# An attention and feed-forward block on one core: reordering the first group's start and the last chunks' end

## The diff under test

In the third unit of the first group (u = 2) the row minima of its first sequence stand in front of the reciprocal left from the unit before, and ScalarE makes the high parts of the next keys and queries before it copies the first pair's output. The fifth pair's weights are split by GpSimd before the group begins, with a semaphore of their own. In the feed-forward step of chunk 14 the residual of chunk 13 is added before the last low part of chunk 15.

```diff
@@ -166,7 +166,8 @@
         mask_zero, mask_drawn, masks_ready = sem("mask_zero"), sem("mask_drawn"), sem("masks_ready")
         w12_hi_ready, w12_ready = sem("w12_hi_ready"), sem("w12_ready")
         wqk_hi_ready, wq_scaled, wqk_ready = sem("wqk_hi_ready"), sem("wq_scaled"), sem("wqk_ready")
-        wqk_mid_hi, wqk_late_hi, wqk_late = sem("wqk_mid_hi"), sem("wqk_late_hi"), sem("wqk_late")
+        wqk_mid_hi, wqk_mid = sem("wqk_mid_hi"), sem("wqk_mid")
+        wqk_late_hi, wqk_late = sem("wqk_late_hi"), sem("wqk_late")
         w_first_hi, w_first_ready = sem("w_first_hi"), sem("w_first_ready")
         wv_hi_ready, wv_ready = sem("wv_hi_ready"), sem("wv_ready")
         wo_hi_ready, wo_ready = sem("wo_hi_ready"), sem("wo_ready")
@@ -356,7 +357,8 @@
             load_x(2, RAW_GROUP, x_rest_in)
             sp.wait_ge(w_first_ready, 1)
             sp.wait_ge(wqk_ready, 2)
-            sp.wait_ge(wqk_late, 2)
+            sp.wait_ge(wqk_mid, 1)
+            sp.wait_ge(wqk_late, 1)
             sp.wait_ge(wv_ready, 2)
             load_x(RAW_GROUP, GROUPS, x_tail_in)
 
@@ -511,6 +513,19 @@
                                    qk_of(w_hi[:, W_G:W_V], m, first, end))
                 last.then_inc(wqk_ready, 1)
 
+            def wqk_mid_parts(first, end):
+
+                pool.wait_ge(wq_scaled, 2)
+                for m in range(2):
+                    last = pool.tensor_scalar(qk_of(w_hi[:, W_G:W_V], m, first, end), qk_of(w_raw, m, first, end), 1.0, 1.0,
+                                              ALU.mult, ALU.mult)
+                last.then_inc(wqk_mid_hi, 1)
+                pool.wait_ge(wqk_mid_hi, 1)
+                for m in range(2):
+                    last = lo_part(qk_of(w_lo[:, W_G:W_V], m, first, end), qk_of(w_raw, m, first, end),
+                                   qk_of(w_hi[:, W_G:W_V], m, first, end))
+                last.then_inc(wqk_mid, 1)
+
             def wq_scale(first, end):
                 a = qk_of(w_raw, 0, first, end)
                 pool.tensor_scalar(a, a, -SCALE, 1.0, ALU.mult, ALU.mult).then_inc(wq_scaled, 1)
@@ -526,6 +541,7 @@
             wqk_low(0)
             wq_scale(2, PAIRS)
             wqk_low(1)
+            wqk_mid_parts(*QK_PIECES[2])
             group(0, first=True)
             with pool.Fori(1, GROUPS - 1) as it:
                 group(it)
@@ -750,8 +766,10 @@
                 before, p = pair_before(it, u, 1)
                 if first and u in (0, 1):
                     pe.wait_ge(wqk_ready, u + 1)
-                if first and u in (3, 4):
-                    pe.wait_ge(wqk_late, u - 2)
+                if first and u == 3:
+                    pe.wait_ge(wqk_mid, 1)
+                if first and u == 4:
+                    pe.wait_ge(wqk_late, 1)
                 if not (last and u == PAIRS - 1):
                     run(("k", *pair_after(it, u)))
                     run(("q", *pair_after(it, u)))
@@ -979,11 +997,13 @@
                         probs_t_out(n * 2 - 2 + hd, hd)
                 else:
                     exponentials(n * 2, 2 * u)
-                if not (first and u < 2):
-                    values_out(n - 2, (u - 2) % PAIRS, first and u == 2)
+                if not (first and u < 3):
+                    values_out(n - 2, (u - 2) % PAIRS, False)
                 if not (last and u == PAIRS - 1 or first and u < 2):
                     evacuate(("k", *pair_after(it, u)))
                     evacuate(("q", *pair_after(it, u)))
+                if first and u == 2:
+                    values_out(n - 2, 0, True)
                 if last and u == PAIRS - 1:
                     f_xnt_out(1, 1)
                 for b in range(2):
@@ -1224,13 +1244,18 @@
                 if left >= 4:
                     dve.wait_ge(f_xn, c + 3)
                     moments(c + 4, c + 3, f_stats, f_mv)
+                if left == 1:
+                    f_residual(c - 1)
                 if left:
                     f_g_out(c + 1, 3)
-                f_residual(c - 1)
+                if left != 1:
+                    f_residual(c - 1)
 
             def unit(it, u, first, last):
                 n = it * PAIRS + u
                 row_maxima(n * 2, 2 * u, first)
+                if first and u == 2:
+                    reciprocals(n * 2 - 1, 2 * u - 1)
                 if first and u == 0:
                     dve.wait_ge(wq_scaled, 2)
                     wqk_high(*QK_PIECES[1]).then_inc(wqk_hi_ready, 1)
@@ -1280,10 +1305,8 @@
                     reciprocals(n * 2, 2 * u)
                     normal_x(1, 1, rstd_ready, xn_ready)
                     dve.wait_ge(x_rest_in, 16)
-                reciprocals(n * 2 + 1, 2 * u + 1)
-                if first and u == 2:
-                    wqk_high(*QK_PIECES[2]).then_inc(wqk_mid_hi, 1)
-                    wqk_late_low(wqk_mid_hi, *QK_PIECES[2])
+                else:
+                    reciprocals(n * 2 + 1, 2 * u + 1)
                 if first and u == 3:
                     wqk_late_low(wqk_late_hi, *QK_PIECES[3])
 
```

## The computation

```python
x = x + attn(layernorm(x))      # 32 sequences of 256 tokens, 128 features
x = x + ffn(layernorm(x))       # 128 -> 512, gelu, 512 -> 128

def attn(x):
    h = silu(x @ W1.T + b1) @ W2.T + b2
    q, k, v = split(h @ Wg.T + bg)            # 16 heads of 64
    dots = q @ k.T * 64 ** -0.5
    dots = where(j >= i + 64, -inf, dots)     # query i, key j
    return (softmax(dots) @ v) @ Wo.T + bo
```

## Where the time went without the edit

| | |
|---|---|
| time, median of 3 runs | 1143.32 us (1143.23 to 1143.61) |
| the profiled execution's own time | 1143.71 us |
| its span | 1141.8 us |
| TensorE busy | 1132.6 us, 99% |
| ScalarE busy | 1017.0 us, 89% |
| VectorE busy | 902.4 us, 79% |
| GpSimd busy | 858.9 us, 75% |
| chain that ended last | TensorE 94%, ScalarE 3%, VectorE 2% |

### Profiler output for the unedited kernel

How to read it: one execution, slowest core, us unless ns; L and a number is a source line. 1 busy time by engine, 2 the same in 40 slices (tenths; PEclk the granted TensorE clock), 3 DMA queues, 4 the chain that set the end, 5 groups by cost and what they waited for, 6 DMA issues and landing times.

```text
span 1141.8 us, 32975 instructions
## 1 busy us (share of the span) xinstructions
PE 1132.6 (99%) x9553; PEld 933.9 (82%) x9553; DVE 902.4 (79%) x3537; ACT 1017.0 (89%) x3076; POOL 858.9 (75%) x1691
## 2 busy tenths in 40 slices
PE   8999999999999999999999999999999999999998
PEld 7788888888888888888888888888888888877887
DVE  8877787778778778777787777877777787887996
ACT  7988898888989898888989888988899898989997
POOL 5997978778787878788887878788787878784220
PEclk9999999999999999999999999999999999999999
DMA  6200000000000000000000000000000000000111
GB/s 190 57 2 3 2 0 0 0 0 0 0 0 0 0 0 0 0 0 0 0 0 0 0 0 0 0 0 0 0 0 0 0 0 0 1 2 10 38 45 56
DMA packets 13123, 11.58 MB, mean 10 GB/s; under 512 B 673, under 2 KB 10401, under 8 KB 13089
## 3 DMA queue, kind: packets, MB, share of 16 engines
q1 hardware_dynamic: 13088, 11.16, 3.3%
HBM read 6.96 MB, written 4.19 MB: 10 GB/s over the span
## 4 chain that ended last, share of the span: by engine, by line
PE 94%; ACT 3%; DVE 2%; issue 0%; DVEq 0%
PE bank L669 18%; PE bank L636 17%; PE bank L214 15%; PE bank L650 14%; PE bank L215 13%; PE bank L216 13%; ACT work L888 1%; PE bank L646 1%; DVE work L1123 1%; PE bank L677 1%; PE bank L601 1%; PE bank L566 1%; PE bank L701 1%; PE bank L783 0%; ACT k_hi L879 0%
## 5 line engine op out<-in xcount | busy, mean ns | idle before, releaser
L888 ACT ACTIVATE work<-work,row_min 128x192 f32<-128x192 f32 (+1 forms) x1024 | 485.1, 478 | 104.2 <-DVE row_min L1123 103.4
L410 POOL TENSOR_SCALAR work<-work,inv_sum 128x256 f32<-128x256 f32 (+2 forms) x1024 | 439.1, 443 | 134.7 <-DVE inv_sum L1132 132.9
L1123 DVE CUSTOM_DVE_ANT_0 work<-bank,mask 128x192 f32<-128x192 f32 (+1 forms) x512 | 169.5, 387 | 78.1 <-PE bank L636 75.0
L669 PE MATMUL bank<-work,v 128*64 128x256 f32 (+1 forms) x2048 | 222.0, 359 | 0.0
L650 PE MATMUL bank<-ident,work 128*128 128x128 f32 x1536 | 202.5, 272 | 0.0
L888 ACT ACTIVATION_READ_ACCUMULATOR work<-work,row_min 128x1 f32 x1024 | 197.2, 193 | 0.0
L650 PEld LDWEIGHTS bank<-ident,work 128*128 128x128 f32 x1536 | 178.8, 140 | 15.1
L669 PEld LDWEIGHTS bank<-work,v 128*64 128x64 f32 x2048 | 135.7, 136 | 59.8 <-issue 0.7
L420 POOL TENSOR_TENSOR o_lo<-o_f,o_hi 128x512 fp32r<-128x512 f32 x128 | 165.7, 1294 | 10.7
L1123 DVE CUSTOM_DVE_ANT_0 work<-bank,mask_turned 128x192 f32<-128x192 f32 (+1 forms) x512 | 168.6, 386 | 0.0
L636 PE MATMUL bank<-k_hi,q_hi 64*128 64x192 f32 (+1 forms) x1024 | 156.5, 301 | 1.5 <-DVE q_lo L1094 0.7
(11 more groups left out here) (151 smaller groups left out, 2498.2 us busy)
## 6 DMA issues: line engine op xcount, KB each, us to landing
out<-x_all SPq DMA_DIRECT2D x15, 256.0 KB, 2.3
x_all<-in_wgt SPq DMA_DIRECT2D x2, 448.0 KB, 4.9
x_all<-in_wgt SPq DMA_DIRECT2D x2, 256.0 KB, 4.2
late_raw<-in_wot SPq DMA_DIRECT2D x1, 512.0 KB, 6.3
late_raw<-in_fw SPq DMA_DIRECT2D x2, 256.0 KB, 6.8
x_all<-in_x SPq DMA_DIRECT2D x2, 128.0 KB, 2.2
x_all<-in_x SPq DMA_DIRECT2D x1, 256.0 KB, 6.4
out<-x_all SPq DMA_DIRECT2D x2, 128.0 KB, 1.9
```

Source lines behind the costliest of these rows:

```text
L410: last = pool.tensor_scalar(a, a, scale, 1.0, ALU.mult, ALU.mult)
L669: last = pe.matmul(dst, v[:, 2 * b + j, head:head + HEAD_DIM], src, start=j == 0, stop=j == 1)
L888: last = act.activation(a, a, ACT.Exp, bias=row_min[:, s % 4, n:n + 1], scale=-1.0, accum_out=row_sum[:, s % 4, n:n + 1])
L1123: last = dve.tensor_tensor_reduce(out=probs[:, s % 4, PROBS_OFF[hd][i]:PROBS_OFF[hd][i] + KEYS[i]], in0=s_ps[s % 2][hd][:, M_OFF[i]:M_OFF[ ...
```

## A guess before measuring

TensorE, 99% busy, was taken to set the loop's time; 1.3 to 1.4 us from the first group plus 0.75 us at the end make about 2.1 us of 1143.32. Likeliest 1141.2 us, 8 in 10 for 1140.6 to 1142.5 us.

## Timing with the edit

About level: a run takes 0.19% less time than it did.

The changed kernel takes 1141.26 us in the median of 19 runs (1141.09 to 1141.64), against 1143.35 us for the kernel before in the same runs (1143.22 to 1143.73). That is 2.09 us or 0.18% less; the ratio is 0.9981 with a 95% interval of 0.9974 to 0.9988.

The account below looks back on a forecast made before the run.

Parts of the forecast that it names:

- a change within 0.2%: Whole kernel: a time within 0.2% of before, chance 0.55; faster by over 0.2% had 0.42, slower 0.03.
- The end: Last chunks: with the residual in an earlier VectorE gap, TensorE's 0.72 us wait goes and about 0.75 us are won.
- The first group's size: First group before about 61 us: 1.41 us go on ScalarE, 1.3 on TensorE; 1.3 to 1.4 us counted.
- The keys: First group, third unit: keys no longer wait behind the 0.67 us output copy; no separate gain was given.
- The sum: Whole kernel: 1.3 to 1.4 us plus 0.75 us, about 2.1 us of 1143.32, or 0.18%.
- The minima and the weights: First group, ScalarE: minima ahead of the reciprocal remove most of 0.59 us; weights off VectorE remove 0.82 us.
- The split: GpSimd, before its first scaling: the fifth pair's weights take 1.8 us and fit barely into 1.92 us idle.
- the strongest way to the other side: First group: GpSimd, late from its first scaling, delays every unit's transposes; ends at 1143.9 us, no chance of its own.
- The late reciprocal: First group: it delays one GpSimd scaling by some 0.2 us, which TensorE's next transposes may feel.

## Review

### Why the prediction was right, and where its steps were not

It forecast 1141.2 us, 2.1 us less than before, and the kernel took 1141.26 us, 2.09 us less than 1143.35 us. It gave 0.55 to a change within 0.2%, and it is 0.18%. That it came so close is in part luck, as two of its sizes were off in opposite directions.

**The main cause.** TensorE waited for other engines in two places of the first group and in one at the end, and three of the four moves take those waits away. Made alone, the residual of chunk 13 moved up took 0.89 us off the median of the kernel before, the fifth pair's weights on GpSimd 1.01 us, and the third unit's minima ahead of the reciprocal 0.64 us. Each of these ratios has an interval that reaches a little past 1.000, but the traces bear them out. In them a lead is how much earlier than in the kernel before TensorE comes to a point of its queue, counted from the same matmul of the second unit. The residual alone won 0.89 us at the end; the weights alone had a lead of 0.93 us at the scores of the first group's seventh unit, and the minima alone 0.60 us. With the whole change the lead there is 1.34 us; with the 0.89 us of the end that makes 2.23 us, 0.14 us off the measured difference. At the transposes of the end itself the trace has a lead of 2.39 us; the interval of the ratio, 0.9974 to 0.9988, covers all of these, and no run tells them apart.

**The end.** The step was that TensorE would go on at once where it had waited 0.72 us for a residual queued behind a low part, worth 0.75 us. The mechanism is right; the term was sized a little low, at 0.89 us measured. The stretch from the low part before to the transposes shrank from 3.28 to 2.39 us. The 0.72 us count from the modelled end of the matmul ahead; from its start to that of the transposes it was 1.01 us (1135.58 to 1136.59) and is 0.12 us (1133.99 to 1134.11).

**The first group's size.** The step was 1.3 to 1.4 us, bounded by TensorE's two waits of 0.7 and 0.6 us. It came out at 1.34 us, but by two misses that cancel: the two waits gave 1.65 us (0.83 and 0.82 us) and the lead grew to 1.73 us, then 0.35 us were given back at the sixth unit's scores.

**The keys.** The step that failed was to name the keys ahead of the output copy among the gains. The sum, which adds up ScalarE's waits for minima of 0.59 and 0.82 us, has no term for them, so the forecast time did not suffer. With this move alone the kernel took 1143.41 us against 1143.32 us. TensorE's first wait shrank by 0.58 us, and its next one, for the turned input's low part, grew from 0.6 to 0.9 us. ScalarE did the same work in another order, so its last exponential of the unit, and VectorE's work behind it, came no sooner: the next reciprocal stood 14.23 us from a fixed matmul in both kernels. Beside the minima the keys added 0.12 us at the first wait and 0.01 us at the seventh unit. In these kernels the fifth pair's weights stood on VectorE behind that reciprocal. In the whole change they do not, and the lead of 0.83 us at the first wait is carried on to the second, where it is 1.65 us (with the weights moved alone, 0.00 and 0.80 us). So the keys may be worth some 0.1 us there; no run has the minima and the weights without the keys, and that stays open.

**The minima and the weights.** These steps were right: ScalarE's waits of 0.59 and 0.82 us went. The minima shorten ScalarE's idle time, not only its order, and kept 0.60 us; the weights kept 0.93 us.

**GpSimd.** The split was estimated at 1.8 us in an idle stretch of 1.92 us; the two halves took 0.56 and 0.88 us, and GpSimd still waited 0.44 us before its first scaling. So the strongest way to the other side, GpSimd late from its first scaling on and giving back more than is won, did not come about. The late reciprocal was to cost some 0.2 us at the next transposes, and TensorE waits 0.2 us for GpSimd there. What the prediction did not see lies further on: once TensorE, ScalarE and VectorE ran ahead, GpSimd, busy for 8.83 of the 9 us from 36 to 45 us, did not keep up, and its subtraction overlapped VectorE's split of the last weights by 0.40 us. That took 1.28 us instead of 0.99 us, and ScalarE's wait for the minima behind it grew from 0.72 to 1.01 us. With the whole change and GpSimd's split of the feed-forward weights put one to two units later the overlap was gone, VectorE's split took 1.00 us, and the lead at the sixth unit's scores was 1.67 us instead of 1.38 us. So that is where 0.3 us of the first group's gain went. That kernel took 1140.58 us, 0.68 us less than the changed one.

### What to carry to other kernels

A reordering within one engine's queue was worth something here where it filled a wait of that engine (the minima, 0.60 us kept); where it only let one consumer go ahead of another (the keys alone, 0.58 us won and 0.02 us kept), the next release in the queue came no sooner. So follow the queue to its next release before counting a gain. Where an engine waits for a short operation queued behind a long wait, as for the residual here, a slot ahead of that wait can be worth the whole wait: VectorE was idle in that slot, and 0.89 us were won. After a change that lets three engines run ahead, look at the fourth: an engine that was off the path and nearly full can become the one that gives the gain back.

### What the runs showed of the hardware

VectorE's subtractions of two SBUF operands depended on what GpSimd did at that moment. Two of 128x384 took 0.99 to 1.00 us in the seven kernels where GpSimd's subtraction had ended before, and 1.28 us in the one where it overlapped their first 0.40 us. Two of 128x128 took 0.84 us after it, and 1.49 us where GpSimd's subtraction of 1.28 us had begun 0.16 us ahead of them. The 0.84 us were not free of GpSimd either: its scaling of two 128x128 tiles ran beside them and took 1.06 us instead of 0.82 us. Two copies of 128x128 into the weights' high parts took 0.94 us in the kernel before, beside GpSimd's subtraction, and 0.39 us where they had started ahead of most of it. It goes the other way too: GpSimd's 64x64 scaling took 0.78 us where VectorE's subtractions of 128x384 had begun ahead of it, 1.00 us in the changed kernel, and 0.31 us where VectorE did no such work.

The Trainium skill, page "SBUF — State Buffer", section "Who interferes with whom", states that a VectorE instruction with two SBUF inputs contends with a GpSimd instruction that reads SBUF. It calls the port pair that the two engines share an exclusive lock, and says that the order of issue decides which of them blocks. These traces agree in direction: the engine that began second took longer than it did otherwise. In size they come near: if VectorE stood still for all of the 0.40 us, that would make 1.40 us of 1.00 us (an estimate from these rows), and 1.28 us were measured.
